# A recurrence over 3136 time steps: one chain of 32 images, or two chains of 16 that take turns

## The chip, the cores and the metric

The kernel runs on one core of a Trainium2 chip. A core has a matrix engine (TensorE, called PE in the profile, with its weight loads as PEld), a vector engine (VectorE, DVE), an engine for activation functions (ScalarE, ACT), a general one (GpSimd, POOL) and one that only starts transfers (SyncE, SP). They run beside each other and wait for each other by semaphores. The metric is the time of one execution on the device in microseconds (us).

## The reference

A network of two layers works on 32 images of 56 x 56 pixels with 128 channels, all in f32: windowed attention and a mixture of experts, then a stage of focal convolutions and a recurrent network. The change touches only the last of these:

```
def _L1_ffn_ref(x, W, V, gamma, beta):       # x: 32 images, T = 3136 pixels, 128 channels
    Wx = jnp.einsum('bti,hi->bth', x, W)
    ...                                      # Wx is normalised over images and pixels, scaled, shifted
    def step(yt, wx_t):
        yt = jax.nn.sigmoid(wx_t + yt @ Vt)
        return (yt, yt)
    _, ys = jax.lax.scan(step, y0, jnp.swapaxes(Wx, 0, 1))
    return jnp.swapaxes(ys, 0, 1)
...
    t = t + _L1_ffn_ref(_ln_t(t), L1_ffn_W, L1_ffn_V, L1_ffn_gamma, L1_ffn_beta)
```

The pixels of an image are the time steps. A step needs the result of the step before, for the same image; the 32 images don't depend on each other.

## The kernel before, in words

The program runs six stages one after the other; the last, `recurrent_stage`, is the recurrence, and its tiles have names that begin with `rec_`. Channels lie on the 128 partitions, images along the free dimension. The 3136 steps are worked through in 196 chunks of 16 (TC). For a chunk, SP loads its pixels (`xin`), DVE takes their mean and variance, POOL normalises them (`xn`), PE transposes them to channels on partitions (`turn_in`, line 2407, four transposes into `pin`), DVE copies them to `xT` (line 2361), and PE multiplies them with the input weights (`drive`, line 2417), in four pieces of 128 columns, into the PSUM bank `ph` of this chunk. The recurrence then adds to that bank and takes the sigmoid, step by step: `add` (lines 2431 to 2437) multiplies the last output (`yT`) with the recurrent weights `vt`, 32 columns, one for each image, in four tiles of 32 output channels; each f32 product runs as two passes, so that an add is eight weight loads and eight matmuls. ACT waits for them (semaphore `added`), takes the sigmoid of the step's 32 columns into `yT` (line 2314) and signals `moved`, for which the next add waits. At the end the chunk's outputs are transposed back (`turn_out`, line 2425), DVE adds the input (line 2368) and SP stores them.

The order on PE is written out by hand in `step` (lines 2439 to 2471), and PE works in it. While chunk n recurs, the sixteen steps also carry the side work of its neighbours: steps t = 0 to 3 one transpose each of chunk n + 1 (`turn_in`), t = 4 to 7 one each of chunk n - 1 (`turn_out`), t = 12 to 15 one piece each of `drive` for chunk n + 1. After that comes filler: four matmuls (32 output channels each) of constant bf16 data into a bank that nobody reads (`p_idle`, line 2466), 256 columns in t = 0 to 7, 384 in t = 8 to 11, none in t = 12 to 15. The first chunk has no `turn_out`, and the last one neither `turn_in` nor `drive`. PE's program is a loop whose turn holds two chunks, with the first two and the last ones outside it (`run_steps`).

Of the kernel before, what the change touches and what calls it, by code (L numbers as in the profile page):

```python
# [19 lines left out]
ACT = mybir.ActivationFunctionType  # L20
AX = mybir.AxisListType

P = 128
C = 128
# [9 lines left out]
BANK = 512  # L34
# [2132 lines left out]
def recurrent_stage(nc, B, x3, gram, W, w_t, v_t, gamma, beta, ident, out):  # L2167
# [6 lines left out]
    TC = 16  # L2174
# [9 lines left out]
    with S.ctx:  # L2184
# [30 lines left out]
        ph = S.ps("ph", [P, 2, BANK])  # L2215
# [9 lines left out]
        added, moved = S.sem("added"), S.sem("moved")  # L2225
# [5 lines left out]
        def column(t):  # L2231

            at = (t % SUB) * ROWS + (t // SUB) * B
            return slice(at, at + B)
# [68 lines left out]
        @block.scalar  # L2303
        def _(act):

            def step(n, first, last):
                a = n.slot(2)
                for t in range(TC):
                    cs = column(t)
                    if t == 0 and first >= 2:  # L2310
                        act.wait_ge(y_turned, n.val(1, -1))
                        act.sem_inc(ticks, 1)
                    act.wait_ge(added, n.val(TC, t + 1))
                    act.activation(yT[:, a, cs], ph[:, a, cs], ACT.Sigmoid).then_inc(moved, 1)  # L2314

            run_steps(act, N, U, step)
# [74 lines left out]
        def _(pe):  # L2391
# [19 lines left out]
            def drive(n, piece):  # L2411

                if piece == 0:
                    pe.wait_ge(xT_out, n.val(1, 1))
                cs = slice(piece * ROWS, (piece + 1) * ROWS)
                for r in range(0, C, 32):
                    ins = pe.matmul(ph[r:r + 32, n.slot(2), cs], wbn[:, r:r + 32], xT[:, n.slot(2), cs],
                                    start=(piece == 0), stop=False, skip_group_check=True)
                if piece == SUB - 1:
                    ins.then_inc(driven, 1)  # L2420
# [10 lines left out]
            def add(n, cs, before):  # L2431


                for r in range(0, C, 32):
                    ins = pe.matmul(ph[r:r + 32, n.slot(2), cs], vt[:, r:r + 32], before, start=False, stop=True,  # L2435
                                    skip_group_check=True)
                ins.then_inc(added, 1)

            def step(n, first, last):
                a = n.slot(2)  # L2440
# [5 lines left out]
                for t in range(TC):  # L2446
                    cs = column(t)
                    if t == 0 and first == 0:

                        add(n, cs, y0[:])  # L2450
                    else:
                        before = yT[:, a, column(t - 1)] if t else yT[:, 1 - a, column(TC - 1)]
                        pe.wait_ge(moved, n.val(TC, t))
                        add(n, cs, before)

                    if t < SUB and last < -1:
                        turn_in(n + 1, t)
                    if SUB <= t < 2 * SUB and first >= 1:
                        turn_out(n - 1, t - SUB, first - 1)
                    if t >= 3 * SUB:  # L2460
                        if last < -1:
                            drive(n + 1, t - 3 * SUB)
                        continue

                    for r in range(0, C, 32):
                        pe.matmul(p_idle[r:r + 32, 0:384 if t >= 2 * SUB else 256], idle_w[:, r:r + 32],  # L2466
                                  idle_x[:, 0:384 if t >= 2 * SUB else 256], start=True, stop=True)
                if last == -1:
                    pe.wait_ge(moved, n.val(TC, TC))
                    for sub in range(SUB):  # L2470
                        turn_out(n, sub, first)
# [98 lines left out]
```

## Time and profile before

| | |
|---|---|
| median of 3 runs | 8685.42 us (8683.92 to 8726.74) |
| span of the profiled execution, first to last instruction | 8678.4 us |
| mean granted clock of TensorE in it | 0.983 |
| busy: PE, DVE, ACT, POOL | 90%, 73%, 52%, 65% of the span |
| the recurrence | 6833 to 8671 us of the span |

The profiled execution has no time of its own beside its span; the span is 7.0 us below the median of the runs. Busy time is the time in which an engine executes something; a share of it says nothing yet on what sets the end. The granted clock is TensorE's clock as the profile records it, 1.00 for 2.4 GHz and 0.50 for 1.2 GHz. Starts and durations in the timeline are rounded to 0.01 us; instructions that follow each other with one line and form are put together there (x8), with the time from the first's start to the last's end.

### The profile page before, as it was taken

To read this page: it belongs to the slowest core of one execution; us is meant where nothing else is said; L and a number is where in the kernel's file an instruction comes from. 1 tells how busy PE (TensorE), PEld (TensorE's weight loads), DVE (VectorE), ACT (ScalarE), POOL (GpSimd) and SP (SyncE) were. 2 spreads that over 40 slices of the span, in tenths; PEclk is the share of its full clock that TensorE was granted. 3 is DMA by queue.
4 is the path that set the end of the run, shared out by engine and by line. 5 is a ranking of instruction groups with operands and counts; after the bars stand their busy time and mean duration, and the time that the engine had idled before them with its cause. 6 is when DMAs were issued, how large, how long until landed. Compare 5 with 4: busy or idle time off the path is not lost. (4 is left out here: it accounts for less than half of the span.)

```text
span 8678.4 us, 336810 instructions
## 1 busy us (share of the span) xinstructions
PE 7853.7 (90%) x120363; PEld 5180.1 (60%) x120363; DVE 6360.4 (73%) x21127; ACT 4495.5 (52%) x12517; POOL 5624.9 (65%) x6959
## 2 busy tenths in 40 slices
PE   7999999979999999869989999997999788888888
PEld 6777777754444444447767766655777555555554
DVE  7999999979999999878857777777888422222222
ACT  5666666645655555559933333335666333333333
POOL 8888888868888888768812222225777544444444
PEclk9999999989999999989999999999999899999999
DMA  1222222211111111148855555538888222222221
GB/s 52 58 58 58 58 58 58 57 55 58 57 56 56 56 59 57 63 157 300 295 189 187 180 188 190 193 132 219 232 231 229 77 56 57 56 56 56 56 57 53
DMA packets 797829, 958.44 MB, mean 110 GB/s; under 512 B 323100, under 2 KB 661825, under 8 KB 773584
## 3 DMA queue, kind: packets, MB, share of 16 engines
q1 hardware_dynamic: 797264, 952.06, 35.9%
q8 instruction: 214, 3.51, 0.2%
q14 instruction: 351, 2.88, 0.1%
HBM read 574.81 MB, written 453.35 MB: 118 GB/s over the span
## 5 line engine op out<-in xcount | busy, mean ns | idle before, releaser
L991 PE MATMUL moe_pe_out<-moe_we,moe_xnT 128*128 128x512 f32 x3136 | 1482.0, 607 | 179.2 <-DVE moe_acc L885 172.3
L1595 PE MATMUL conv_pc<-conv_c,conv_toep 64*64 64x432 f32 (+1 forms) x12260 | 1356.3, 527 | 2.5 <-ACT conv_c L1497 2.5
L2314 ACT ACTIVATE rec_yT<-rec_ph 128x32 f32<-128x32 f32 x3136 | 618.3, 197 | 1242.5 <-PE rec_ph L2435 1242.5
L787 ACT ACTIVATE moe_scaled<-moe_pe_out,moe_gate 128x128 f32<-128x128 f32 x3136 | 892.0, 367 | 692.6 <-PE moe_pe_out L991 690.6
L991 PEld LDWEIGHTS moe_pe_out<-moe_we,moe_xnT 128*128 128x128 f32 x3136 | 546.8, 191 | 942.4 <-issue 940.9
L1452 POOL TENSOR_TENSOR conv_g<-conv_c,conv_gate 128x896 f32<-128x896 f32 x128 | 366.6, 2864 | 1123.8 <-DVE conv_out L1565 1086.2
L2361 DVE COPY rec_xT<-rec_pin 128x512 f32<-128x512 f32 x196 | 135.6, 692 | 1240.1 <-PE rec_pin L2407 1240.1
L1595 PEld LDWEIGHTS conv_pc<-conv_c,conv_toep 64*64 64x64 f32 (+1 forms) x12260 | 855.3, 133 | 310.9 <-issue 108.8
L2435 PE MATMUL rec_ph<-rec_yT,rec_vt 128*32 128x32 f32 x25080 | 844.5, 207 | 195.5 <-ACT rec_yT L2314 120.8
L307 POOL TENSOR_SCALAR att_xn<-att_xin,att_mv,att_rstd 128x128 f32<-128x128 f32 x1024 | 881.9, 871 | 54.1 <-POOL att_rstd L303 54.1
L2435 PEld LDWEIGHTS rec_ph<-rec_yT,rec_vt 128*32 128x32 f32 x25080 | 496.9, 108 | 646.9 <-ACT rec_yT L2314 608.9
L2466 PE MATMUL rec_p_idle<-rec_idle_x,rec_idle_w 128*32 128x256 bf16 (+1 forms) x9408 | 718.5, 299 | 0.0
L725 POOL TENSOR_TENSOR moe_paired<-moe_scaled 128x256 f32<-128x256 f32 x784 | 582.6, 743 | 171.2 <-ACT moe_scaled L787 150.6
L2289 POOL TENSOR_SCALAR rec_xn<-rec_xin,rec_mv,rec_rstd 128x127 f32<-128x127 f32 x784 | 634.0, 821 | 41.5 <-POOL rec_rstd L2286 41.5
L2284 POOL TENSOR_SCALAR rec_rstd<-rec_mv 128x4 f32<-128x4 f32 x196 | 45.6, 233 | 893.0 <-DVE rec_mv L2356 863.7
L1595 PE MATMUL conv_pc<-conv_cin,conv_toep 64*64 64x448 f32 (+1 forms) x3048 | 522.1, 536 | 56.6 <-DMA conv_toep<-rows_dram 33.9
L1470 ACT ACTIVATE conv_c<-conv_pc,conv_gap 128x448 f32<-128x448 f32 x256 | 148.2, 630 | 689.7 <-PE conv_pc L1595 689.7
L718 POOL TENSOR_SCALAR moe_xn<-moe_xin,moe_mv,moe_rstd 128x127 f32<-128x127 f32 x560 | 483.8, 864 | 0.4 <-POOL moe_rstd L712 0.4
L1932 ACT ACTIVATE mod_z<-mod_xin,mod_nmean,mod_rstd_x 112x128 f32<-112x128 f32 x896 | 368.9, 483 | 168.8 <-DVE mod_nmean L2038 167.2
L330 ACT ACTIVATE att_prT<-att_pb 128x512 f32<-128x512 f32 x512 | 287.6, 597 | 234.1 <-PE att_pb L519 234.1
L312 POOL TENSOR_TENSOR att_xin<-att_xin,att_bproj 128x512 f32<-128x512 f32 x256 | 389.0, 1520 | 21.4
L733 POOL TENSOR_TENSOR moe_others<-moe_paired 128x128 f32<-128x128 f32 x784 | 360.4, 460 | 51.4 <-DVE moe_acc L930 33.9
(212 smaller groups left out, 19859.0 us busy)
## 6 DMA issues: line engine op xcount, KB each, us to landing
conv_toep<-rows_dram SPq DMA_DIRECT2D x32, 2304.0 KB, 13.7
c<-foc_cs SPq DMA_DIRECT2D x32, 1792.0 KB, 10.9
conv_cin<-c SPq DMA_DIRECT2D x32, 1792.0 KB, 10.2
ctx_all<-conv_out SPq DMA_DIRECT2D x32, 1792.0 KB, 6.5
att_xin<-x_windows SPq DMA_DIRECT2D x512, 98.0 KB
moe_xin<-x SPq DMA_DIRECT2D x112, 448.0 KB, 3.5
x<-moe_acc SPq DMA_DIRECT2D x112, 448.0 KB, 2.7
foc_xin<-x SPq DMA_DIRECT2D x32, 1568.0 KB, 8.3
```

The costliest lines, as they stand in the source:

```text
L307: ins = pool.tensor_scalar(xn[:, a, t, :], xin[:, s, t, :], mv[:, a, t, 0:1], rstd[:, a, t:t + 1], ALU.subtract, ALU.mult)
L312: pool.tensor_tensor(xin[:, s, :, :], xin[:, s, :, :], bproj[:].unsqueeze(1).to_broadcast([P, PAIRS, C]), ALU.add).then_inc(bproj_added, 1)
L718: pool.tensor_scalar(xn[:, a, t, 0:C - 1], xin[:, n.slot(4), t, 0:C - 1], mv[:, a, t, 0:1], rstd[:, a, t:t + 1], ALU.subtract, ALU.mult).t ...
L725: pool.tensor_tensor(paired[:, b, :, :], scaled[:, b, 0:2, :], scaled[:, b, 2:4, :], ALU.add)\
L787: ins = act.activation(scaled[:, b, e, :], pe_out[:, b, 1, e * C:(e + 1) * C], ACT.Identity, scale=g)
L991: pe.matmul(pe_out[:, b, half, :], xnT[:, n.slot(2), t, :], we[:, half * 4:half * 4 + 4, :].rearrange("d e c -> d (e c)"), start=True, sto ...
L1595: return pe.matmul(image_pairs(pc[k], half)[m0:m1, :, i0:i1], w, tile[r0:r1, images(half), i0 + away:i1 + away], start=start, stop=True, s ...
L1932: ins = act.activation(z[:, b, t, 0:C], xin[:, m.slot(2), GRP * c + t, :], ACT.Identity, bias=nmean[:, b, t:t + 1], scale=rstd_x[:, b, t:t ...
L2289: ins = pool.tensor_scalar(xn[:, a, t, 0:C - 1], xin[:, n.slot(4), t, 0:C - 1], mv[:, a, t, 0:1], rstd[:, a, t:t + 1], ALU.subtract, ALU.mult)
L2314: act.activation(yT[:, a, cs], ph[:, a, cs], ACT.Sigmoid).then_inc(moved, 1)
L2435: ins = pe.matmul(ph[r:r + 32, n.slot(2), cs], vt[:, r:r + 32], before, start=False, stop=True, skip_group_check=True)
L2466: pe.matmul(p_idle[r:r + 32, 0:384 if t >= 2 * SUB else 256], idle_w[:, r:r + 32], idle_x[:, 0:384 if t >= 2 * SUB else 256], start=True, ...
```

## The change

The 32 images become two halves of 16, each a chain of its own: own semaphores (`added` and `moved` are now two each), own PSUM bank (`ph` has four banks, for two chunks and two halves), 16 columns to an add and to a sigmoid. In a step PE first adds for half 0, then does the side work of the step (or, where there is none, 128 columns of filler), then adds for half 1, then runs 128 columns of filler. ACT takes the sigmoids of half 0 and half 1 in turn. `drive` writes to the banks of both halves, with 64 columns to each, read from `xT` in four runs of 16. The last chunk waits for both halves before its outputs are transposed.

```
-        ph = S.ps("ph", [P, 2, BANK])
+        ph = S.ps("ph", [P, 2, 2, BANK])
...
-        added, moved = S.sem("added"), S.sem("moved")
+        added, moved = S.sems("added", 2), S.sems("moved", 2)
...
-                    act.wait_ge(added, n.val(TC, t + 1))
-                    act.activation(yT[:, a, cs], ph[:, a, cs], ACT.Sigmoid).then_inc(moved, 1)
+                    for half in range(2):
+                        act.wait_ge(added[half], n.val(TC, t + 1))
+                        act.activation(yT[:, a, column(t, half)], ph[:, a, half, sums(t)], ACT.Sigmoid).then_inc(moved[half], 1)
...
-                for r in range(0, C, 32):
-                    ins = pe.matmul(ph[r:r + 32, n.slot(2), cs], wbn[:, r:r + 32], xT[:, n.slot(2), cs],
-                                    start=(piece == 0), stop=False, skip_group_check=True)
+                out = slice(piece * TT * HALF, (piece + 1) * TT * HALF)
+                for half in range(2):
+                    x = xT[:, n.slot(2), cs].rearrange("p (t b) -> p t b", b=B)[:, :, half * HALF:(half + 1) * HALF]
+                    for r in range(0, C, 32):
+                        ins = pe.matmul(ph[r:r + 32, n.slot(2), half, out].rearrange("p (t b) -> p t b", b=HALF), wbn[:, r:r + 32], x,
+                                        start=(piece == 0), stop=False, skip_group_check=True)
...
+            def add(n, t, half, first):
+                if t == 0 and first == 0:
+                    before = y0[:, 0:HALF]
+                else:
+                    before = yT[:, n.slot(2), column(t - 1, half)] if t else yT[:, 1 - n.slot(2), column(TC - 1, half)]
+                    pe.wait_ge(moved[half], n.val(TC, t))
                 for r in range(0, C, 32):
-                    ins = pe.matmul(ph[r:r + 32, n.slot(2), cs], vt[:, r:r + 32], before, start=False, stop=True,
+                    ins = pe.matmul(ph[r:r + 32, n.slot(2), half, sums(t)], vt[:, r:r + 32], before, start=False, stop=True,
                                     skip_group_check=True)
-                ins.then_inc(added, 1)
+                ins.then_inc(added[half], 1)
+            def idle(columns):
+                for r in range(0, C, 32):
+                    pe.matmul(p_idle[r:r + 32, 0:columns], idle_w[:, r:r + 32], idle_x[:, 0:columns], start=True, stop=True)
...
                 for t in range(TC):
-                    cs = column(t)
...
+                    add(n, t, 0, first)
                     if t < SUB and last < -1:
                         turn_in(n + 1, t)
-                    if SUB <= t < 2 * SUB and first >= 1:
+                    elif SUB <= t < 2 * SUB and first >= 1:
                         turn_out(n - 1, t - SUB, first - 1)
-                    if t >= 3 * SUB:
-                        if last < -1:
-                            drive(n + 1, t - 3 * SUB)
-                        continue
-
-                    for r in range(0, C, 32):
-                        pe.matmul(p_idle[r:r + 32, 0:384 if t >= 2 * SUB else 256], idle_w[:, r:r + 32],
-                                  idle_x[:, 0:384 if t >= 2 * SUB else 256], start=True, stop=True)
+                    elif t >= 3 * SUB and last < -1:
+                        drive(n + 1, t - 3 * SUB)
+                    else:
+                        idle(128)
+                    add(n, t, 1, first)
+                    idle(128)
```

## Rows read from the trace of the kernel before

**Rows 1.** Windows: busy us per engine (instructions), granted clock, DMA share, GB/s.
```profile
6833.00:6843.40 10.40, 9.51 (x184) 4.66 (x188) 1.85 (x9) 2.56 (x13) 4.82 (x7) 0.50 0.01 2
7000.00:8600.00 1600.00, 1429.68 (x36936) 817.61 (x36936) 435.11 (x1710) 539.37 (x2736) 769.23 (x1026) 1.00 0.21 56
8660.20:8662.70 2.50, 1.67 (x56) 0.82 (x56) 0.00 (x0) 0.79 (x4) 0.00 (x0) 1.00 0.04 10
8662.80:8670.50 7.70, 6.74 (x122) 3.45 (x124) 0.69 (x1) 2.17 (x11) 0.00 (x0) 0.50 0.14 36
```

**Rows 2.** The tile `rec_ph`, whole run: count, min/median/max ns, first and last start.
```profile
L2435 PE MATMUL rec_ph<-rec_yT,rec_vt x25080: 192/216/263, 6834.1 to 8670.5; 128*32 128x32 f32 x200
...
L2417 PE MATMUL rec_ph<-rec_xT,rec_wbn x6272: 272/275/423, 6830.7 to 8659.8; 128*32 128x128 f32 x196
L2314 ACT ACTIVATE rec_yT<-rec_ph x3136: 197/197/198, 6832.8 to 8670.8; 128x32 f32<-128x32 f32 x196
```

**Rows 3.** Waits, 7000 to 8600 us: total us, times, longest.
```profile
ACT rec_yT L2314 <- PE rec_ph L2435: 1060.8, 2736, 0.5
```

**Rows 4.** Timeline of a step, t = 8: start, duration, [idle before].
```profile
7504.65 0.27 PE L2435 MATMUL rec_ph<-rec_yT,rec_vt 128*32 128x32 f32 x8 [0.15 <-ACT rec_yT L2314]
...
7504.73 0.35 PE L2466 MATMUL rec_p_idle<-rec_idle_x,rec_idle_w 128*32 128x384 bf16 x4
7504.98 0.20 ACT L2314 ACTIVATE rec_yT<-rec_ph 128x32 f32<-128x32 f32 x1 [0.39 <-PE rec_ph L2435]
```

**Rows 5.** Timeline of a step with t = 3.
```profile
7501.14 0.16 PEld L2435 LDWEIGHTS rec_ph<-rec_yT,rec_vt 128*32 128x32 f32 x8
...
7501.34 0.14 PEld L2407 LDWEIGHTS rec_pin<-rec_idn,rec_xn 128*128 128x128 f32 x1
...
7501.47 0.20 ACT L2314 ACTIVATE rec_yT<-rec_ph 128x32 f32<-128x32 f32 x1 [0.39 <-PE rec_ph L2435]
7501.59 0.10 PEld L2466 LDWEIGHTS rec_p_idle<-rec_idle_x,rec_idle_w 128*32 128x32 bf16 x4
...
7501.72 0.16 PEld L2435 LDWEIGHTS rec_ph<-rec_yT,rec_vt 128*32 128x32 f32 x8
```

**Rows 6.** Timeline of PE, first chunk, t = 13 and 14.
```profile
6842.48 0.34 PE L2435 MATMUL rec_ph<-rec_yT,rec_vt 128*32 128x32 f32 x8
6842.61 0.63 PE L2417 MATMUL rec_ph<-rec_xT,rec_wbn 128*32 128x128 f32 x8
...
6843.26 0.46 PE L2417 MATMUL rec_ph<-rec_xT,rec_wbn 128*32 128x128 f32 x8
```

**Rows 7.** Part 5 of the page: count, busy us, mean ns, idle.
```profile
L1932 ACT ACTIVATE mod_z<-mod_xin,mod_nmean,mod_rstd_x 112x128 f32<-112x128 f32 x896 | 368.9, 483 | 168.8 <-DVE mod_nmean L2038 167.2
L330 ACT ACTIVATE att_prT<-att_pb 128x512 f32<-128x512 f32 x512 | 287.6, 597 | 234.1 <-PE att_pb L519 234.1
```

**Rows 8.** Groups by line and form, 7000 to 8600 us.
```profile
L2466 PE MATMUL rec_p_idle<-rec_idle_x,rec_idle_w 128*32 128x256 bf16 x5472 | 401.1, 283 | 0.0
...
L2466 PE MATMUL rec_p_idle<-rec_idle_x,rec_idle_w 128*32 128x384 bf16 x2736 | 237.3, 327 | 0.0
L2425 PE MATMUL rec_pout<-rec_idn,rec_yT 128*128 128x128 f32 x684 | 225.1, 329 | 0.0
```

**Rows 9.** Timeline of ACT, an earlier stage.
```profile
6441.30 1.65 ACT L1932 ACTIVATE mod_z<-mod_xin,mod_nmean,mod_rstd_x 112x128 f32<-112x128 f32 x4 [0.43 <-DVE mod_nmean L2038]
```

**Rows 10.** Timeline of PE, last chunk, t = 4 (the three before wait alike).
```profile
8662.50 0.27 PE L2435 MATMUL rec_ph<-rec_yT,rec_vt 128*32 128x32 f32 x8 [0.21 <-ACT rec_yT L2314]
8662.70 0.48 PE L2425 MATMUL rec_pout<-rec_idn,rec_yT 128*128 128x128 f32 x1
```

**Rows 11.** Timeline of ACT, first chunk.
```profile
6835.31 0.20 ACT L2314 ACTIVATE rec_yT<-rec_ph 128x32 f32<-128x32 f32 x1 [0.65 <-PE rec_ph L2435]
...
6837.65 0.20 ACT L2314 ACTIVATE rec_yT<-rec_ph 128x32 f32<-128x32 f32 x1 [0.46 <-PE rec_ph L2435]
...
6843.53 0.20 ACT L2314 ACTIVATE rec_yT<-rec_ph 128x32 f32<-128x32 f32 x1 [0.46 <-PE rec_ph L2435]
```

More of the change, by code:

```diff
@@ L2229, in recurrent_stage, with column, sums @@
         CONSTS = 16 * 7
-        def column(t):
-            at = (t % SUB) * ROWS + (t // SUB) * B
-            return slice(at, at + B)
+        HALF = B // 2
+        def column(t, half):
+            at = (t % SUB) * ROWS + (t // SUB) * B + half * HALF
+            return slice(at, at + HALF)
+        def sums(t):
+            at = (t % SUB) * TT * HALF + (t // SUB) * HALF
+            return slice(at, at + HALF)
         @block.sync
@@ L2429, in _ @@
             pe.wait_ge(setup, 13)
-            def add(n, cs, before):
+            def add(n, t, half, first):
[4 more added lines that the diff above has]
+                    pe.wait_ge(moved[half], n.val(TC, t))
                 for r in range(0, C, 32):
-                    ins = pe.matmul(ph[r:r + 32, n.slot(2), cs], vt[:, r:r + 32], before, start=False, stop=True,
+                    ins = pe.matmul(ph[r:r + 32, n.slot(2), half, sums(t)], vt[:, r:r + 32], before, start=False, stop=True,
                                     skip_group_check=True)
-                ins.then_inc(added, 1)
+                ins.then_inc(added[half], 1)
+            def idle(columns):
+                for r in range(0, C, 32):
+                    pe.matmul(p_idle[r:r + 32, 0:columns], idle_w[:, r:r + 32], idle_x[:, 0:columns], start=True, stop=True)
             def step(n, first, last):
-                a = n.slot(2)
                 if first == 0:
@@ L2446, in step @@
                 for t in range(TC):
[L2447 to L2454, printed above, removed]
+                    add(n, t, 0, first)
                     if t < SUB and last < -1:
                         turn_in(n + 1, t)
-                    if SUB <= t < 2 * SUB and first >= 1:
+                    elif SUB <= t < 2 * SUB and first >= 1:
                         turn_out(n - 1, t - SUB, first - 1)
-                    if t >= 3 * SUB:
-                        if last < -1:
-                            drive(n + 1, t - 3 * SUB)
-                        continue
-                    for r in range(0, C, 32):
-                        pe.matmul(p_idle[r:r + 32, 0:384 if t >= 2 * SUB else 256], idle_w[:, r:r + 32],
-                                  idle_x[:, 0:384 if t >= 2 * SUB else 256], start=True, stop=True)
+                    elif t >= 3 * SUB and last < -1:
[4 more added lines that the diff above has]
+                    idle(128)
                 if last == -1:
-                    pe.wait_ge(moved, n.val(TC, TC))
+                    for half in range(2):
+                        hold(pe, moved[half], n.val(TC, TC), ticks)
                     for sub in range(SUB):
```

## The prediction

> **What bounds the kernel now.** I read the windows view first, to find the stage that the diff touches and its clock [rows 1]. The recurrence runs from 6833 to 8671 us [rows 2], 1838 us or 21% of the span. In the 1600 us window the sigmoid ran in 2736 steps [rows 3], so one time step takes 1600 / 2736 = 0.585 us, at a granted clock of 1.00 (2.4 GHz) [rows 1]. There are 196 chunks of 16 steps, 3136 steps in all.
>
> The view of waits says what a step consists of [rows 3]: ACT waits for the matmuls of line 2435 before every one of those 2736 sigmoids, 1060.8 / 2736 = 0.39 us each, and its own work is 197 ns [rows 2]; together that is the step. So the step is a closed chain: 0.20 us of sigmoid, 0.05 to the next add, 0.33 from its first matmul to the next sigmoid [rows 4, 5]. The sums of busy time would mislead here: PE is busy for 1430 of the 1600 us [rows 1], yet it adds nothing to the step, since all its other work fits into the time in which it waits for ACT.
>
> The timeline shows what that other work is. In t = 8 to 11, 384 filler columns follow the add, and PE still idles 0.15 us [rows 4]. In the eight transposing steps (t = 0 to 7), add, transpose and 256 columns of filler follow each other, and the next add's weight load starts 0.05 us after the sigmoid's end all the same [rows 5]. In t = 12 to 15 it is eight driving matmuls of 128 columns (shown where they first come, at half the clock) [rows 6]. The chain sets all three kinds of step, not PE.
>
> **The change part by part.**
>
> *Half as many columns per chain.* The chain of each half is the old one with 16 columns in place of 32. ACT: 512 columns take 597 ns [rows 7] and 32 take 197 [rows 2], that is 0.83 ns a column; 16 fewer save 13 ns, so 184. PE: the shortest add matmul (32 columns) took 192 ns, the shortest driving one (128) 272 [rows 2], again 0.83 ns a column, in each of the two passes of an f32 product; 16 fewer save 13 ns if the first pass is hidden behind the second one's weight loads, 27 if not. The number of instructions doesn't fall (eight loads, eight matmuls per add). I take 13: the chain becomes 585 - 13 - 13 = 559 ns. Splitting the batch doesn't shorten the recurrence otherwise: 3136 steps still follow each other in each half.
>
> *Two chains on PE, with the side work between them.* PE takes its work in order: add A, side work, add B, filler, next add A. If B waits, A's next add waits behind it. In a transposing step: add to transpose 0.20 us [rows 5], less 0.013 for the columns; transpose to the next 32-wide weight load 0.25 to 0.26 [rows 5]; add B to filler matmul 0.08 to 0.09 [rows 4], less 0.013; filler of 128 columns about 0.05 (128 columns more took 327 instead of 283 ns [rows 8]). The sum is 0.187 + 0.26 + 0.07 + 0.05 = 0.57 us. If the next add's weights load under the filler it is 0.54, and the chain's 559 counts; if the filler has to drain as the transpose does, it is near 0.61. I take 573. In the filler steps the sum is 2 x (0.07 + 0.05) = 0.24, in the driving steps 0.08 + 4 x 0.053 (sixteen matmuls of 64 columns in place of eight of 128, the same columns in all) + 0.12 = 0.41; the 559 of the chain covers both.
>
> *Two chains on ACT.* In a transposing step add B comes 0.45 us after add A and 0.13 before the next one, so two sigmoids of 184 ns start 0.13 apart. Four back to back of 483 ns [rows 7] took 1.65 us [rows 9], 0.39 apart: they overlap by 0.09, so 0.09 is enough here and ACT costs nothing. Without that overlap it would cost 0.05 in these steps.
>
> So with the clock held a chunk takes 8 x 573 + 8 x 559 = 9.06 us instead of 9.36, and the recurrence saves 196 x 0.304 = 60 us.
>
> *The filler.* This is the part that decides. Per step it goes from 256 columns to 128 in the transposing steps, from 384 to 2 x 128 in t = 8 to 11, from none to 128 in the driving steps. It hides behind ACT and costs no time before; what it does is seen where it is missing. The last chunk has no transposes in t = 0 to 3: four times one add and 256 columns of filler, PE waiting 0.21 us for ACT [rows 10]. The clock was 1.00 through those four steps and 0.50 (1.2 GHz) right after them [rows 1]: the transpose at 8662.70 takes 0.48 us [rows 10] against 0.33 [rows 8]. With 384 columns in t = 8 to 11 it never fell in the 171 chunks of the 1600 us window [rows 1]. After the change t = 8 to 11 carry what lost the clock there, 256 columns of filler and 32 columns of adds, in steps 5% shorter; and the steps ahead of them have lost half of their filler. So I expect the clock to fall in or right after t = 8 to 11 of most chunks. It comes back only after much work: at the recurrence's start it stayed at 0.50 through four transposing steps, four with 256 columns, four with 384 and into the second driving step, where at 6843.26 the driving matmuls get short [rows 1, 6, 11].
>
> A rule speaks against that. The Trainium skill ("TensorE: Matmul & The Clock Gate", section Why this matters for your kernels) has it that long idle gaps of PE between bursts of matmuls bring the clock down; there are none here, before or after, so by it this part costs nothing and the sum is 8625 us. The trace doesn't bear it out: the fall at 8662.7 came with no wait of PE over 0.21 us [rows 10].
>
> *The price of a step at 1.2 GHz.* A filler or driving step took 0.653 us (nine from 6837.65 to 6843.53), a transposing one 0.85 [rows 11]. With the column savings (13 ns on ACT, 27 on PE) a filler step becomes 0.613. The transposing step was already bound by PE: half of the filler gone, -0.11, the second add with its 0.10, so 0.85 again. The driving step becomes bound by PE: 0.13 to the first pass [rows 6]; 128 columns in two passes at 1.67 ns (423 against 263 ns at the most for 128 and 32 columns [rows 2]), 0.43; add B 0.10; filler 0.11: 0.77. Against 2.4 GHz that is +0.05, +0.28 and +0.21 us.
>
> How many steps? At the least the four driving steps, which bring the clock back: 4 x 0.21 = 0.84 us a chunk. If the return comes late or is missed, transposing steps are added; two more make it 1.40. I take 1.0 us a chunk, near the lower end since the driving steps have more work than any before: 196 us.
>
> *The rest.* The PSUM banks, the split of the matmuls of line 2417 and the last two waits of the final chunk lie beside the chain; ACT's part of it covers them.
>
> **Sum.** The profiled execution has a span of 8678.4 us, 7.0 below the median of the runs, 8685.4; I take the 7.0 for what lies around it. 8678.4 - 60 + 196 = 8814 of span, + 7 = **8821 us**.
>
> **The rivals.**
> 1. *The clock holds.* For it: steps are shorter, the driving steps have more work than before, and 256 columns lost the clock in a single stretch. Then it is 8685 - 60 = 8625 us; with no delay from PE's order 8604. It decides if the thinnest steps still carry enough. Chance 0.28.
> 2. *The gain is eaten without the clock, or the clock falls seldom.* If the transposing step takes 0.611 (one drain more), 8 x (0.585 - 0.611) + 8 x 0.026 = 0: 8685, between 8642 and 8729. For it: the matrix of a transpose is 128 wide, an add's 32, and each change between them cost 0.2 us or more [rows 5]. Chance 0.13.
> 3. *The clock stays down nearly throughout.* Then a chunk takes 8 x 0.85 + 4 x 0.613 + 4 x 0.77 = 12.33 us, the recurrence 2417 instead of 1834: 9268. Against it: driving matmuls like those that fill the driving steps brought the clock back at the start [rows 6]. The Trainium skill (same page, Part 4: PE-mode transpose) says that transposes don't count for the clock as other matmuls do; by it this rival gains, since the transposing steps keep 128 columns. The trace gives the transposes some weight: where only they were missing, the clock fell [rows 10]. Chance 0.09.
>
> **How the numbers follow.** The forecast, a clock lost and regained in most chunks, has 0.50; its own range is 8730 (the driving steps in two chunks of three) to 8890 (six steps in each). Within 0.5% (43 us) is about what a measurement of this kernel can't tell from no change. Faster by more: rival 1, 0.28. Same: rival 2, 0.13. Slower: 0.50 + 0.09 = 0.59. The range for 8 in 10 goes from 8615 (most of rival 1) to 8885.
>
> **What would show it.** Right: a granted clock in the recurrence well under 1.00, near 0.8, and matmuls of one line with two sets of durations; sigmoids of 184 ns; at full clock 0.56 us a step in t = 8 to 15, 0.57 in the transposing ones; at half clock 0.61, 0.77, 0.85. Wrong: a clock of 1.00 through the stage (rival 1 or 2, told apart by the length of a transposing step), steps over 0.59 us at full clock. The forecast fails first if 256 filler columns with two adds hold the clock.

## The result, and the profile after

| | before | after |
|---|---|---|
| median | 8706.06 us (4 runs) | 9376.76 us (4 runs, 9372.33 to 9400.45) |
| span of the profiled execution | 8678.4 us | 9370.7 us |
| recurrence, first to last sigmoid | 1838.0 us [rows 2] | 2526.7 us |
| packets of PE's instruction queue | 214 | 649 |

The ratio is 1.0791 [1.0765, 1.0816]. The four runs of before fall into two groups, 8684 and 8685 us, and 8727 twice; against either the change is slower by 7.4% or more. The forecast was 8821 us, 1.6% slower; it came to 7.9%. The whole difference lies in the recurrence: 2526.7 - 1838.0 = 689 of 692 us of span.

The page of after has these rows: the clock, queue 8 of part 3 (packets, MB, share of the engines), which brings instructions and on which the argument rests, and the shares of the chain that ended last (part 4):

```profile
PEclk9999999999999999899999999999978777777777
...
q8 instruction: 649, 10.63, 0.5%
...
PE 21%; issue 5%; ACT 1%; ACTq 0%; POOL 0%; DVE 0%
```

and the same row of queue 8 of the kernel before:

```profile
q8 instruction: 214, 3.51, 0.2%
```

Queue 8 brought 435 packets more, and 5% of the span is "issue", time in which an engine waited for nothing that the profile shows. The waits of after, 7000 to 8600 us, name the place; they answer to [rows 3]:

```profile
ACT rec_yT L2321 <- PE rec_ph L2450: 907.8, 2096, 5.4
PEld rec_ph L2450 <- issue: 266.5, 246, 5.3
PE rec_ph L2450 <- issue: 225.2, 115, 5.2
PEld rec_ph L2450 <- ACT rec_yT L2321: 191.8, 874, 0.4
...
PEld rec_ph L2427 <- issue: 47.3, 31, 2.1
```

No wait of ACT or PE was above 0.5 us in this window before; now ACT waits up to 5.4 us for an add whose weight loads themselves wait for nothing that the profile shows ("issue"). The windows (columns as in [rows 1]) give the clock, first over the same 1600 us, then in a chunk that ran undisturbed, in the stall a chunk later, and right behind that stall:

```profile
7000.00:8600.00 1600.00, 1300.48 (x50611) 975.24 (x50605) 315.57 (x1240) 687.30 (x3969) 557.91 (x744) 0.77 0.17 44
7094.50:7103.50 9.00, 8.56 (x405) 6.52 (x396) 2.54 (x10) 5.20 (x32) 4.50 (x6) 1.00 0.14 37
7112.70:7117.60 4.90, 0.27 (x9) 0.24 (x9) 0.00 (x0) 0.00 (x0) 0.00 (x0) 0.91 0.17 35
7117.80:7126.00 8.20, 7.00 (x184) 4.70 (x183) 2.51 (x10) 3.02 (x17) 1.50 (x3) 0.50 0.02 6
```

The second row is a full chunk with the thin filler at a clock of 1.00; the third has nine matmuls in 4.9 us; and in the fourth the clock is 0.50. The counts also give the size of PE's loop turn: 3969 sigmoids are 124 chunks (32 each), 50611 / 124 = 408 matmuls a chunk and as many weight loads, 1632 of both in a turn of two chunks. Before it was 36936 / 171 = 216, or 864 [rows 1].

The timeline of PE shows where in the turn the stall lies:

```profile
7111.87 0.41 PE L2427 MATMUL rec_ph<-rec_xT,rec_wbn 128*32 128x64 f32 x16
7112.17 0.26 PE L2450 MATMUL rec_ph<-rec_yT,rec_vt 128*32 128x16 f32 x8
7112.26 0.24 PE L2456 MATMUL rec_p_idle<-rec_idle_x,rec_idle_w 128*32 128x128 bf16 x4
7117.33 0.31 PE L2450 MATMUL rec_ph<-rec_yT,rec_vt 128*32 128x16 f32 x8 [4.84 <-issue]
7117.57 0.48 PE L2414 MATMUL rec_pin<-rec_idn,rec_xn 128*128 128x128 f32 x1
```

Driving matmuls, add B and the filler of t = 15, then 4.84 us of nothing, then add A and the transpose of t = 0: the stall lies at the jump back to the head of the loop. The transpose takes 0.48 us behind it, as at half the clock in [rows 10]. The Trainium skill ("Runtime: NRT & Kernel Launch", section Instruction fetch mechanics) says that a taken branch to code that an engine doesn't hold has to fetch it first; the trace agrees, with 4.84 us here.

Not every jump costs this. Count the turns from the sigmoid of half 0 in the last t = 15 to the next such one. In the turn of these rows, from 7112.1 to 7141.7 us, queue 8 brings nine packets:

```profile
q8 instruction: 9, 0.15, 2.4%
```

In the turn before, 7091.6 to 7112.1 us, it brings none, and there is one stall, at its very start, in the driving matmuls just ahead of the jump:

```profile
7093.25 0.43 PE L2427 MATMUL rec_ph<-rec_xT,rec_wbn 128*32 128x64 f32 x16 [1.71 <-issue]
```

So it goes on through the stage: in 47 of the 95 turns PE stands still for over 3 us behind the jump, and for another 1.3 and 1.0 us (means) at two later places of the turn's first chunk; the turns between take no packets. The two kinds take 29.8 and 22.6 us (medians), against 18.1 by the undisturbed steps below.

Away from the stalls the steps are what they were forecast to be. ACT's timeline in the undisturbed chunk (each x2 is the sigmoid of half 1 and the next one of half 0, so from row to row is a step):

```profile
7095.46 0.31 ACT L2321 ACTIVATE rec_yT<-rec_ph 128x16 f32<-128x16 f32 x2 [0.26 <-PE rec_ph L2450]
...
7098.91 0.31 ACT L2321 ACTIVATE rec_yT<-rec_ph 128x16 f32<-128x16 f32 x2 [0.27 <-PE rec_ph L2450]
7099.47 0.34 ACT L2321 ACTIVATE rec_yT<-rec_ph 128x16 f32<-128x16 f32 x2 [0.25 <-PE rec_ph L2450]
...
7102.82 0.34 ACT L2321 ACTIVATE rec_yT<-rec_ph 128x16 f32<-128x16 f32 x2 [0.21 <-PE rec_ph L2450]
```

The first two rows are six transposing steps apart, 3.45 / 6 = 0.575 us each; the last two are six filler or driving steps apart, 3.35 / 6 = 0.558. At half the clock, in an earlier chunk:

```profile
7018.49 0.37 ACT L2321 ACTIVATE rec_yT<-rec_ph 128x16 f32<-128x16 f32 x2 [0.47 <-PE rec_ph L2450]
...
7022.66 0.37 ACT L2321 ACTIVATE rec_yT<-rec_ph 128x16 f32<-128x16 f32 x2 [0.46 <-PE rec_ph L2450]
7023.27 0.37 ACT L2321 ACTIVATE rec_yT<-rec_ph 128x16 f32<-128x16 f32 x2 [0.24 <-PE rec_ph L2450]
...
7025.11 0.37 ACT L2321 ACTIVATE rec_yT<-rec_ph 128x16 f32<-128x16 f32 x2 [0.24 <-PE rec_ph L2450]
7025.83 0.37 ACT L2321 ACTIVATE rec_yT<-rec_ph 128x16 f32<-128x16 f32 x2 [0.35 <-PE rec_ph L2450]
...
7027.27 0.37 ACT L2321 ACTIVATE rec_yT<-rec_ph 128x16 f32<-128x16 f32 x2 [0.35 <-PE rec_ph L2450]
```

Transposing 4.17 / 5 = 0.834, filler 1.84 / 3 = 0.613, driving 1.44 / 2 = 0.72 us. The tile `rec_ph` gives the durations; it answers to [rows 2]:

```profile
L2450 PE MATMUL rec_ph<-rec_yT,rec_vt x50160: 176/203/237, 6837.9 to 9363.1; 128*32 128x16 f32 x200
...
L2427 PE MATMUL rec_ph<-rec_xT,rec_wbn x12544: 216/223/317, 6834.5 to 9352.6; 128*32 128x64 f32 x200
L2321 ACT ACTIVATE rec_yT<-rec_ph x6272: 178/183/186, 6836.6 to 9363.3; 128x16 f32<-128x16 f32 x196
```

**Where the 689 us come from.** Undisturbed chunks of 8 x 0.575 + 8 x 0.558 = 9.06 us make 1776, 62 less than before. The waits of weight loads for "issue" are 266.5 + 47.3 = 314 us in 124 chunks, about 496 in 196. What is left, 689 + 62 - 496 = 255 us, is put down to steps at half the clock. Counted step by step, 1396 of the 3135 steps lie mostly at half the clock; at the differences above (0.834 - 0.575, 0.613 - 0.558, 0.72 - 0.558) they make 254 us, which agrees.

### The profile page after: what moved, and what is told of

It reads as the page before. It is cut to its first block and busy times, and to the rows that moved or that the text cites. A ratio compares the mean times of both kernels' runs of the same rounds, so it can differ in the third digit from the quotient of the medians.

```text
span 9370.7 us, 415309 instructions
## 1 busy us (share of the span) xinstructions
PE 8278.1 (88%) x158043; PEld 5806.7 (62%) x158043; DVE 6360.8 (68%) x21127; ACT 4963.9 (53%) x15653; POOL 5625.7 (60%) x6959
## 5 line engine op out<-in xcount | busy, mean ns | idle before, releaser
L2321 ACT ACTIVATE rec_yT<-rec_ph 128x16 f32<-128x16 f32 x6272 | 1086.9, 183 | 1462.5 <-PE rec_ph L2450 1453.7
L2450 PE MATMUL rec_ph<-rec_yT,rec_vt 128*32 128x16 f32 x50160 | 1444.9, 206 | 392.7 <-issue 345.1
L2450 PEld LDWEIGHTS rec_ph<-rec_yT,rec_vt 128*32 128x32 f32 x50160 | 1121.8, 126 | 850.7 <-issue 406.1
L2456 PE MATMUL rec_p_idle<-rec_idle_x,rec_idle_w 128*32 128x128 bf16 x15728 | 955.0, 240 | 1.3 <-issue 1.3
L2456 PEld LDWEIGHTS rec_p_idle<-rec_idle_x,rec_idle_w 128*32 128x32 bf16 x15728 | 532.8, 113 | 2.0 <-issue 1.8
L2427 PE MATMUL rec_ph<-rec_xT,rec_wbn 128*32 128x64 f32 x12544 | 395.2, 255 | 71.7 <-issue 70.8
```

What stands on the lines that cost most here:

```text
L2321: act.activation(yT[:, a, column(t, half)], ph[:, a, half, sums(t)], ACT.Sigmoid).then_inc(moved[half], 1)
L2427: ins = pe.matmul(ph[r:r + 32, n.slot(2), half, out].rearrange("p (t b) -> p t b", b=HALF), wbn[:, r:r + 32], x, start=(piece == 0), stop= ...
L2450: ins = pe.matmul(ph[r:r + 32, n.slot(2), half, sums(t)], vt[:, r:r + 32], before, start=False, stop=True, skip_group_check=True)
L2456: pe.matmul(p_idle[r:r + 32, 0:columns], idle_w[:, r:r + 32], idle_x[:, 0:columns], start=True, stop=True)
```

## The experiments

The theory after the result, called "code" in the expectations: PE's loop turn has grown from 864 to 1632 matmuls and loads, is no longer kept, and has to be fetched again and again; the stall that follows the jump back also costs the clock. The rival, called "filler", is the prediction's: the thin filler loses the clock, and the stalls are by the way. All times are medians of the runs given; where there is one run, it says so.

| kernel | matmuls and loads a turn | packets of queue 8 | clock, 7000 to 8600 us | us |
|---|---|---|---|---|
| before | 864 | 214 | 1.00 | 8682 to 8706 |
| after | 1632 | 649 | 0.77 | 9376.76 |
| e1, before with a turn twice as long | 1728 | 635 | 0.85 | 8996.66 |
| e2, after with wider driving matmuls | 1504 | 224 | 1.00 | 8708.22 |
| e3, after with the filler doubled | 1632 | 649 | 0.84 | 9365.7 |
| e4, before with the filler thinned | 864 | 214 | 0.91 | 8778.17 |
| e7, after with fewer filler instructions | 1504 | 224 | 1.00 | 8689.76 |
| e10, the same in t = 8 to 11 alone | 1568 | 225 | 1.00 | 8690.06 |
| e8, e2 without a loop | none | 776 | 0.90 | 9079.65 |
| e5, e2 with PE's branch moved | 1504 | 224 | 1.00 | 8695.49 |
| e6, e5 with less filler | 1440 | 223 | 1.00 | 8689.04 |
| e9, e6 with ACT's branch moved too | 1440 | 223 | 1.00 | 8689.13 |
| e11, e9 with the driving pieces earlier | 1408 | 223 | 1.00 | 8670.1 |
| e12, e11 without filler in t = 0 to 7 | 1280 | 220 | 0.96 | 8678.54 |

The second column is worked out from the matmul and sigmoid counts in the windows, as above.

**e1, the long turn alone**, in the kernel before:

```
-            run_steps(pe, N, U // 2, step)
+            run_steps(pe, N, U, step)
```

> The kernel before, with four chunks to a turn of PE's loop in place of two: the same work in the same order, but 1728 matmuls and weight loads a turn, as many as in the changed kernel (1632). Theory code (a turn of that length is not kept and is loaded anew each time; PE stalls at the turn, and the stalls lose the clock): per turn the changed kernel lost (482 us of stalls + 268 us of slow clock) / 96 = 7.8 us, so 48 turns lose some 375 us: about 9080 us, with some 300 code packets more, stalls of 1 to 5 us, and a clock near 0.8 in the recurrence. Theory filler (thinner filler loses the clock, as predicted): no filler is changed, so 8685 to 8727 us as before, clock 1.00.

8996.66 us (one run; before on the same chip 8688.14): +308 with nothing changed but the length of PE's turn, and it is queue 8 that grows, from 214 to 635 packets. The theory of code had the cause, and a price somewhat too high (9080). Waits and window, 7000 to 8600 us:

```profile
ACT rec_yT L2314 <- PE rec_ph L2435: 1139.5, 2312, 4.3
...
PEld rec_ph L2435 <- issue: 135.4, 36, 4.2
```

```profile
7000.00:8600.00 1600.00, 1349.81 (x31220) 749.87 (x31216) 368.09 (x1441) 457.22 (x2312) 653.19 (x869) 0.85 0.20 51
```

2312 steps are 36 turns of 64, and there are 36 stalls: one a turn, 135.4 / 36 = 3.8 us on average. The clock falls to 0.85 with the whole filler of before in place. So a stall alone costs time and clock.

**e2, a shorter turn in the changed kernel.** A driving piece feeds one half with 128 columns instead of both with 64 each; eight driving matmuls a step instead of sixteen, and the same columns:

```
+                half, j = piece // 2, piece % 2
+                cs = slice(2 * j * ROWS, (2 * j + 2) * ROWS)
...
-                for half in range(2):
```

> The changed kernel, with the driving matmuls of a step put together: eight of 128 columns for one half in place of sixteen of 64 for both. The same columns, all filler kept, 1504 matmuls and loads a turn in place of 1632. Theory code: if 1504 are few enough to be kept, no stalls, 96 turns without reloading, clock 1.00, steps of 0.575 and 0.558 us: recurrence 1778 us, in all 8625 to 8650 us, faster than both kernels. If they are still too many, about 9300. Theory filler: the clock still falls after t = 8 to 11 of most chunks: 8800 to 8900 us, matmul records of two lengths without any stall.

8708.22 us (10 runs), ratio to before 1.0019 [1.0000, 1.0038], where the theory of code had 8625 to 8650: the stalls, the packets and the fall of the clock are gone, with the filler as thin as in the change.

```profile
7000.00:8600.00 1600.00, 1519.47 (x63996) 1072.38 (x63990) 432.65 (x1700) 893.76 (x5444) 767.61 (x1022) 1.00 0.21 56
```

But the 62 us of the shorter chain don't show in the time. The step between the turns took 1.04 to 1.13 us instead of 0.558. PE's weight loads and ACT there:

```profile
7500.82 0.16 PEld L2450 LDWEIGHTS rec_ph<-rec_yT,rec_vt 128*32 128x32 f32 x8 [0.16 <-ACT rec_yT L2321]
7500.88 0.12 PEld L2456 LDWEIGHTS rec_p_idle<-rec_idle_x,rec_idle_w 128*32 128x32 bf16 x4
7501.33 0.39 PEld L2450 LDWEIGHTS rec_ph<-rec_yT,rec_vt 128*32 128x32 f32 x8 [0.34 <-ACT rec_yT L2321]
```

```profile
7500.58 0.36 ACT L2321 ACTIVATE rec_yT<-rec_ph 128x16 f32<-128x16 f32 x2 [0.19 <-PE rec_ph L2450]
7501.14 0.18 ACT L2321 ACTIVATE rec_yT<-rec_ph 128x16 f32<-128x16 f32 x1 [0.20 <-PE rec_ph L2450]
7501.85 0.18 ACT L2321 ACTIVATE rec_yT<-rec_ph 128x16 f32<-128x16 f32 x1 [0.53 <-PE rec_ph L2450]
```

Between the filler of t = 15 (7500.88) and add A of t = 0 (7501.33) lies 0.45 us with PE's branch, and that add's loads take 0.39 instead of 0.16 us. The row names ACT as the releaser, but the sigmoid that add A needs, of half 0 in t = 15, is the second of the two at 7500.58 and ended at 7500.94; the one at 7501.14 is that of half 1. In the kernel before the branch lies in the 0.36 us in which PE waits for ACT anyway, and no step there is longer:

```profile
7508.15 0.16 PEld L2435 LDWEIGHTS rec_ph<-rec_yT,rec_vt 128*32 128x32 f32 x8 [0.36 <-ACT rec_yT L2314]
...
7508.74 0.16 PEld L2435 LDWEIGHTS rec_ph<-rec_yT,rec_vt 128*32 128x32 f32 x8 [0.36 <-ACT rec_yT L2314]
```

**e3 and e4, the filler alone.** In e3 every filler of the changed kernel has 256 columns, with the same number of instructions:

```
-                        idle(128)
+                        idle(256)
                     add(n, t, 1, first)
-                    idle(128)
+                    idle(256)
```

In e4 the kernel before has 256 columns in t = 8 to 11 and 128 in t = 0 to 7:

```
-                        pe.matmul(p_idle[r:r + 32, 0:384 if t >= 2 * SUB else 256], idle_w[:, r:r + 32],
+                        pe.matmul(p_idle[r:r + 32, 0:256 if t >= 2 * SUB else 128], idle_w[:, r:r + 32],
```

> The changed kernel with 256 columns in each filler in place of 128: the same number of instructions, twice the filler. Theory code: the stalls stay (480 us), and so does most of the slow clock that follows them; the transposing step gets 0.05 us longer: 9380 to 9500 us. Theory filler: the clock holds outside the stalls, which takes off most of the 268 us: 9150 to 9250 us.

> The kernel before with its filler cut as in the change: 128 columns in the transposing steps in place of 256, 256 in t = 8 to 11 in place of 384, none in the driving steps. The code is as long as before. Theory filler: the clock falls in most chunks and comes back in driving steps: 8800 to 9000 us, clock under 0.9 in the recurrence. Theory code: nothing is lost by thinner filler alone, 8685 to 8727 us, clock 1.00.

e3 took 9365.7 us (one run), 0.1% less than the change, with all stalls: more filler brings some of the clock back (0.84 for 0.77), and its longer steps (0.61 us for a transposing one) take it away. The filler theory had 9150 to 9250, the theory of code 9380 to 9500. Its window and its wait of weight loads, 7000 to 8600 us:

```profile
7000.00:8600.00 1600.00, 1324.04 (x50356) 984.68 (x50355) 315.31 (x1240) 707.30 (x3952) 556.03 (x741) 0.84 0.17 43
```

```profile
PEld rec_ph L2450 <- issue: 317.9, 489, 5.3
```

e4 took 8778.17 (one run), +90, and there the filler theory has the cause right, with a price somewhat too high (8800 to 9000), and the theory of code is wrong: no stall, no fetch, and the clock still falls. Its window and PE's wait for ACT:

```profile
7000.00:8600.00 1600.00, 1422.92 (x35975) 822.93 (x35974) 424.83 (x1670) 526.82 (x2665) 749.57 (x998) 0.91 0.21 55
```

```profile
PE rec_ph L2435 <- ACT rec_yT L2314: 126.8, 610, 0.2
```

No matmul of an add waited over 0.2 us for ACT there. So thin filler alone does cost the clock in one chain, as the prediction read from [rows 10]. Two chains with the change's columns of filler keep it when nothing is fetched again (e2 above, e10 below: 1.00).

**e7 and e10, the same length by another route.** Both keep the sixteen narrow driving matmuls. e7 replaces the two fillers of t = 8 to 11 by one of 256 columns and has none in t = 12 to 15:

```
-                        idle(128)
+                        idle(256)
                     add(n, t, 1, first)
-                    idle(128)
+                    if t < 2 * SUB:
+                        idle(128)
```

e10 does the first of these alone:

```
-                        idle(128)
+                        idle(256 if 2 * SUB <= t < 3 * SUB else 128)
                     add(n, t, 1, first)
-                    idle(128)
+                    if not 2 * SUB <= t < 3 * SUB:
+                        idle(128)
```

> The changed kernel with its sixteen driving matmuls of 64 columns a step kept, and as many instructions fewer by another way: no filler in the driving steps, and one filler of 256 columns instead of two of 128 in t = 8 to 11. PE's loop turn has 1504 matmuls (each with its weight load) as in the kernel with the regrouped driving matmuls, instead of 1632. Theory that the length of the turn is what counts: no stalls of 5 us, about 220 packets on the queue of PE's instructions, a clock near 1.00, 8690 to 8730. Theory that the narrow driving matmuls are the cause, or the filler's missing columns (there are fewer here): stalls or a low clock as in the changed kernel, 9200 to 9400.

> The changed kernel with one filler of 256 columns in place of two of 128 in t = 8 to 11, and nothing else: 1568 matmuls and weight loads in PE's loop turn, halfway between the 1504 that stayed loaded and the 1632 that did not. By the theory of length either 8690 to 8730 with some 220 packets on the queue of PE's instructions, or stalls of several us in each turn and 9300 to 9400; a result between would say that only part of a turn is loaded again. By the rival, that the second filler beside the driving matmuls is what hurts, the stalls stay whole: 9340 to 9380, since the driving steps are unchanged.

8689.76 and 8690.06 us (one run each). The window of e10, which has only 64 matmuls and loads a turn fewer than the change, and the columns of filler that the change has:

```profile
7000.00:8600.00 1600.00, 1544.31 (x67232) 1133.34 (x67235) 436.33 (x1715) 885.34 (x5487) 772.76 (x1031) 1.00 0.21 56
```

A turn of 1568 is kept, one of 1632 isn't; the 4% between them are worth 687 us. The work and the columns are the same, so this decides for the length of the turn.

**e8, no loop at all**, so that no jump is taken:

```
-            run_steps(pe, N, U // 2, step)
+            straight_steps(N, U // 2, step)
```

> The kernel with the regrouped driving matmuls, its PE program written out straight over all 196 chunks, with no loop turn at all, so that every instruction has to be loaded once and no branch jumps back. Theory that the jump back to a place that is no longer kept costs the stall, and loading in sequence keeps ahead of the work: no stalls of several us, about 8640 to 8670 (8708 less 95 turns of 0.5 us). Theory that the rate of loading is the limit, a packet of 16 KB each 3.7 us as seen after the stalls, three packets a chunk: about 11 us a chunk in place of 9.1, stalls spread over all steps, a clock well under 1.00, 9000 or more.

9079.65 us (one run): the rate of fetching is the limit. Queue 8 and the waits, 7000 to 8600 us:

```profile
q8 instruction: 419, 6.86, 1.9%
```

```profile
ACT rec_yT L2321 <- PE rec_ph L2450: 786.2, 2229, 1.9
PEld rec_ph L2450 <- issue: 133.6, 191, 1.8
```

419 packets in 1600 us are one in 3.8 us; 4569 sigmoids in that window are 142.8 chunks, 11.2 us each, and 2.93 packets or 48 KB each, some 64 bytes for each of its 752 matmuls and loads. By that, as an estimate, the kept turn of e10 is about 100 KB and the one that isn't kept 104. The section of the Trainium skill named above gives the cost of branches as a reason to unroll fully; here the measurement goes against it, a straight program being 371 us slower than the loop of e2.

**e5, e6, e9, e11, e12: what the loop's turn costs, and whether two chains can be faster.** The lengths of steps from here on are medians, from start to start of the sigmoids of half 0. In e5 add B of t = 15 moves behind PE's branch:

```
+                if first != 0:
+                    add(n - 1, TC - 1, 1, first)
+                    idle(128)
                 for t in range(TC):
...
-                    add(n, t, 1, first)
-                    idle(128)
+                    if t < TC - 1 or last == -1:
+                        add(n, t, 1, first)
+                        idle(128)
```

> The kernel with the regrouped driving matmuls (8708 us), with one thing moved: the add of half 1 for t = 15 and the filler behind it stand at the head of the next chunk's step, so that the branch of PE's loop turn comes between the driving matmuls and that add, and no longer between add B and the next add A. Theory that the branch itself (about 0.45 us on PE) is what is left of the excess at t = 31 of each turn of two chunks: there it has PE's wait of about 0.43 us to hide in, the step there falls from 1.07 to about 0.6 us, 95 turns x 0.45 us = 43 us less, 8655 to 8675. Rival, that what is left is instructions being loaded behind the branch, wherever it stands: 8700 to 8715, the excess moves to the place of the branch.

8695.49 us (10 runs; 1.0004 [0.9992, 1.0017] to before), between the two forecasts: the step between the turns fell to 0.78 us in every other turn and stayed long, 1.19, in the rest. ACT's turn has four chunks, so it branches in every other turn of PE; that these are the long ones is what e9 tries. e6 takes filler away besides (64 columns behind add B in t = 0 to 7, none in t = 12 to 15, twice 256 in t = 8 to 11):

```
-                    idle(128)
...
-                        idle(128)
+                        idle(256)
...
-                        idle(128)
+                    if t < 3 * SUB:
+                        idle(64 if t < 2 * SUB else 256)
```

> The kernel before this one (the branch moved), with less filler where PE is the bound: 64 columns instead of 128 behind add B in the transposing steps, none behind the moved add of t = 15, none in the driving steps, 256 columns twice instead of 128 twice in t = 8 to 11. Theory that PE's order sets the transposing step (0.575 us) and the chain of half A the others (0.558): the transposing step falls to 0.558, 196 x 8 x 0.017 us = 27 us less, 8625 to 8650, if the clock holds. Theory that filler as thin as this loses the clock by itself: a granted clock well under 1.00 in the recurrence, cold transposing steps of 0.8 us, 8750 or more.

8689.04 us (12 runs; 1.0000 [0.9984, 1.0016]), neither forecast. The clock held, but the transposing step stayed at 0.575 us with half of its filler, and 256 columns made t = 8 0.60. e9 moves ACT's branch in the same way as PE's, drives twice in t = 14 and not in t = 15, and has 128 columns twice in t = 8 again:

```
...
+                if first != 0:
+                    sigmoid(n - 1, TC - 1, 1)
...
+                    for half in range(2 if t < TC - 1 or last == -1 else 1):
+                        sigmoid(n, t, half)
...
+                        if t < TC - 1:
+                            drive(n + 1, t - 3 * SUB)
+                        if t == TC - 2:
+                            drive(n + 1, SUB - 1)
...
-                        idle(256)
+                        idle(256 if t > 2 * SUB else 128)
...
-                        idle(64 if t < 2 * SUB else 256)
+                        idle(64 if t < 2 * SUB else 256 if t > 2 * SUB else 128)
```

> The kernel with less filler and PE's branch moved (8689 us), with three things more: ACT's sigmoid of half 1 for t = 15 stands at the head of the next chunk, so that ACT's branch too falls between the two halves; the fourth driving piece goes with the third, so that PE has only add A in front of its branch in t = 15; in t = 8 the filler is 128 columns twice, as in the changed kernel. The traces gave t = 31 a step of 0.77 us in every turn of PE and 1.16 in every second one, in which ACT branches too, against 0.558. Theory that both branches are seen because the two chains leave less waiting to hide them in: 47 x 0.39 us from ACT's and some 95 x 0.15 us from PE's, and 190 x 0.04 us in t = 8, 18 + 14 + 8 = 40 us less, 8640 to 8660. Rival, that the time is spent by instructions arriving late and only shifts to where the branch now is: 8680 to 8695.

8689.13 us (12 runs; 1.0002 [0.9987, 1.0017]), the time that the rival had. The two lengths between the turns became 0.71 and 0.80 us, so ACT's branch was the cause of the longer one; but the gain went into t = 14, where two driving pieces take 0.638 us, and into t = 15 (0.63 to 0.71). e11 drives in t = 11 to 14 instead, which leaves filler to t = 8 to 10 alone besides that of the transposing steps:

```
-                    elif t >= 3 * SUB and last < -1:
-                        if t < TC - 1:
-                            drive(n + 1, t - 3 * SUB)
-                        if t == TC - 2:
-                            drive(n + 1, SUB - 1)
+                    elif 3 * SUB - 1 <= t < TC - 1 and last < -1:
+                        drive(n + 1, t - 3 * SUB + 1)
-                    else:
-                        idle(256 if t > 2 * SUB else 128)
+                    elif t < TC - 1:
+                        idle(256 if t > 2 * SUB + 1 else 128)
...
-                    if t < 3 * SUB:
+                    if t < 3 * SUB - 1:
```

and e12 is e11 without the filler of the transposing steps:

```
-                    if t < 3 * SUB - 1:
-                        idle(64 if t < 2 * SUB else 256 if t > 2 * SUB else 128)
+                    if 2 * SUB <= t < 3 * SUB - 1:
+                        idle(256 if t > 2 * SUB else 128)
```

> The kernel with both branches moved (8689 us), with the four driving pieces one step earlier, at t = 11 to 14 in place of t = 12, 13 and twice in 14; t = 15 has only add A ahead of the branch, and t = 11 no filler. In that kernel the steps t = 14 and 30 took 0.638 us, t = 15 0.633 to 0.67 and t = 31 0.75, against 0.558. Theory that PE's order makes these steps: 190 x 0.08 us at t = 14 and 30, 95 x 0.07 at t = 15 and a little at t = 31, some 20 to 25 us less, 8660 to 8672 if the clock holds with filler in t = 8 to 10 alone. Rival, that the excess only shifts to another step of the turn, since what is short is the arrival of instructions: 8680 to 8695.

> The kernel before this one, without any filler in the eight transposing steps (two adds and a transpose a step are left); the filler of t = 8 to 10 stays. Theory that the filler behind add B is a part of the 0.575 us of a transposing step, and that a second chain's matmuls hold the clock without it: up to 196 x 8 x 0.017 = 27 us less than with it, 8635 to 8650. Theory that thin filler loses the clock: granted clock clearly under 1.00 in the recurrence and cold transposing steps of 0.8 us, 8720 to 8900. If the filler is no part of the transposing step: the time of the kernel with it, within 10 us.

e11: 8670.1 us (12 runs) against 8682.22 of before, 0.9984 [0.9969, 0.9998], as its theory had it: the only version whose interval lies under 1, and by less than the 0.5% that counts here as a difference. e12: 8678.54 (10 runs), 0.9992 [0.9972, 1.0012]. Both of its theories were half right. Without filler the transposing step is 0.558 us, the chain's own; but the clock is 0.96 over the window that has 1.00 in e11, and the two about cancel (8.4 us, with intervals that overlap). The window of e11, then that of e12:

```profile
7000.00:8600.00 1600.00, 1526.19 (x60984) 1079.23 (x60983) 442.29 (x1740) 929.83 (x5545) 778.58 (x1039) 1.00 0.22 57
7000.00:8600.00 1600.00, 1521.65 (x55224) 1063.53 (x55220) 438.12 (x1721) 886.48 (x5520) 778.32 (x1038) 0.96 0.21 57
```

## Why the prediction was wrong

**The step that failed** is the part on two chains on PE. It counted instructions (an add of 16 columns has as many as one of 32, sixteen driving matmuls take the place of eight) and priced only their time on the engine; under *The rest* it put the split of the driving matmuls beside the chain, at nothing. The term that is missing is their code: the turn grew by 768 matmuls and loads past what is kept. It measured about 496 us of stalls, of which some 40 may be the branch that e10 shows without any fetching (e1: 308 us in all from a longer turn alone; e10: 64 fewer matmuls and loads, and 687 us back). The row that bears on it was on the page of before: 214 packets of 16 KB on queue 8 in the whole program, of which four fell in 6850 to 8600 us, so the loop was kept; whether a longer one would be was not asked.

**The clock.** Forecast 196 us, measured some 255: near in size, by luck, for the cause is another. The signs that the prediction named for being right, a clock near 0.8 (0.77) and matmuls with two sets of durations, came true with it. The prediction had the filler lose the clock in t = 8 to 11. In the changed kernel it holds there: 1.00 through the undisturbed chunk, and 1.00 in e2, e7 and e10 with filler like the change's or less. It falls in the stall (0.91 over its 4.9 us) and is low behind it (0.50); with twice the filler and the same stalls less is lost (e3: 0.84 for 0.77). It returns by the driving steps, as forecast, where no stall comes between. The condition named at the end, "if 256 filler columns with two adds hold the clock", is met. The rule of the Trainium skill ("TensorE: Matmul & The Clock Gate", section Why this matters for your kernels), that long idle gaps bring the clock down, was set aside because there were to be no gaps; the stalls are such gaps, and the trace of after agrees with it. The fall without a gap is real too (e4, e12).

**The steps** came out as worked out: 0.575 and 0.558 us at full clock (forecast 0.573 and 0.559), 0.834, 0.613 and 0.72 at half (0.85, 0.613, 0.77), the sigmoid 183 ns (184). The 0.02 us of the transposing step are PE's order, as the sum had it (e12: without the filler 0.558); but the sum priced the filler by its columns, and half of them (e6) left the step at 0.575. ACT cost nothing away from its branch.

**The rivals.** With the length mended (e7, e10) the clock holds and the time is 8690, not rival 1's 8625. So rival 2's result holds, "the gain is eaten", by a step it didn't name. The recurrence of e10 takes 1845 us, 69 more than the 1776 of undisturbed chunks. The step between the turns, 0.98 us on average instead of 0.558, makes 40 of them; about 9 lie in the first two and the last two chunks, and some 20 in other steps of the turns, 5 of these in t = 15. The last 20 were not traced to a cause. Rival 3's 9268 is the nearest number to the result, and its cause is not: by the clock of 0.77, PE was at half the clock for 46% of the 1600 us window and not for nearly all of it. The branches cost nothing in one chain, where PE waits 0.36 us in each step, and are seen in two, which use that time.

**What stays open:** why the change fetches nine packets (about 147 KB) in every second turn and none in the other, where e1 fetches some nine in each (326 in 36 turns), and why a turn that needs about 104 KB isn't kept.

## What to carry to other kernels

Count the instructions of a loop turn on the engine that sets the end before doubling them: up to 1568 matmuls and loads a turn were kept here, and 1632 cost 5 us a turn on average and the clock with it. Look at the packets of the engine's instruction queue in both profiles first; a number that grows by several packets a turn, on average, is a loop that is fetched again. When a change takes away the waiting in a chain, ask what was hidden in it: here the branches of two engines, which gave back what the shorter steps had gained.

## What the runs showed of the hardware

- PE kept a loop turn of 1568 matmuls and loads and not one of 1632, which it fetched in every second turn (nine packets, then none); one of 1728 it fetched in every turn. By e8's 64 bytes each, the limit is estimated between some 100 and 104 KB.
- Fetching in sequence (e8) brought PE one packet of 16 KB in 3.8 us, too slow for 752 matmuls and loads in 9.1 us.
- The jump of PE's loop put 0.45 us between the last filler and the next add, and that add's loads took 0.23 us more, even where the code was kept (e2).
- The clock is lost in two ways: in a stall of 4.84 us (the change), and without any wait of a matmul over 0.2 us where filler was thin (e4). Two chains with 64 columns of filler in a transposing step held it (e6), with none they lost it in part (e12).
